# Convolution steps reordered: X results on three PSUM banks behind four tiles, products ahead of the step's FFN tiles, two homes for the first partial sums

## What was changed

Three things in the steps, and three in the loads.

- X results take three banks in turn instead of two, and inverse results two instead of three. The ten X results of a step stand behind four tiles instead of three: 3 behind the last FFN tile and 2, 2 and 3 behind the q tiles, instead of 3, 3 and 4 behind the q tiles. Before the first step 12 X results are computed instead of 20; step 0 computes the 18 that make up for it.
- VectorE's order in a step: `combine(s, 0)` directly after `multiply(s, 0)` and before the first FFN tile; `multiply(s, 1)` before the second `y2`; `combine(s, 1)` after the last FFN tile. ScalarE runs each gelu one tile after its FFN tile.
- The partial sums of c = 0 have two homes by the parity of the group for both halves m (before: only for m = 1). The wait for the inverse transforms of the group before therefore moves from c = 0 to c = 1.
- Loads: the forward table waits for 16 normalized tiles; the inverse table is issued 8 weight units later; the 32 reloads of spilled activations (`arow`) are let out one for each FFN tile instead of all at once.

```diff
--- before.py
+++ after.py
@@ -232,14 +232,14 @@
         ta = alloc(SB, "ta", 2 * 4 * GS)
         tb = alloc(SB, "tb", 2 * 4 * GS)
         pr = alloc(SB, "pr", 2 * 4 * 2 * GS)
-        pr1 = alloc(SB, "pr1", 2 * GS)
+        pr1 = alloc(SB, "pr1", 2 * 2 * GS)
         SB.close()
         SK.close()
 
         def prod_part(g, m, c):
 
-            if m == 1 and c == 0 and g % 2 == 1:
-                return pr1[:, :]
+            if c == 0 and g % 2 == 1:
+                return pr1[:, 2 * m * GS:2 * (m + 1) * GS]
             return pr[:, (8 * m + 2 * c) * GS:(8 * m + 2 * c + 2) * GS]
 
 
@@ -407,11 +407,11 @@
         def step_tiles(s):
 
             tiles = [("F", 2 * s, 0), ("F", 2 * s, 1), ("F", 2 * s + 1, 0), ("F", 2 * s + 1, 1)]
-            nx = [0, 0, 0, 0]
+            nx = [3, 3, 2, 3] if s == 0 else [0, 0, 0, 3]
             if s + 1 < 16:
                 tiles += [("Q", s + 1, x) for x in range(3)]
-                nx += [3, 3, 4] if s + 2 < 16 else [0, 0, 0]
-            return list(zip(tiles, nx))
+                nx += [2, 2, 3]
+            return list(zip(tiles, nx if s + 2 < 16 else [0] * 7))
 
         blk = S.enter_context(nc.Block())
 
@@ -436,6 +436,7 @@
                     E.dma_start(out=dskb, in_=d_dskip[g]).then_inc(s_dsk, 16)
             for i in range(8):
                 unit(i)
+            E.wait_ge(s_nrm, 16)
             E.dma_start(out=fwdk[:, :], in_=d_fwd[:, :]).then_inc(s_tab, 16)
             ssm_load(0)
             nk = 1
@@ -447,11 +448,10 @@
                     nk += 1
                 unit(2 * pair)
                 unit(2 * pair + 1)
-            for i in range(UB, UB + 4):
-                unit(i)
-            E.wait_ge(s_win, 16)
-            E.dma_start(out=invt[:, :], in_=d_inv[:, :]).then_inc(s_invt, 16)
-            for i in range(UB + 4, len(units)):
+            for i in range(UB, len(units)):
+                if i == UB + 12:
+                    E.wait_ge(s_win, 16)
+                    E.dma_start(out=invt[:, :], in_=d_inv[:, :]).then_inc(s_invt, 16)
                 unit(i)
 
 
@@ -553,6 +553,8 @@
             for i in range(2):
                 E.wait_ge(s_ast[i], 16 * ROWS_B // 2)
             for r in range(ROWS_B):
+
+                E.wait_ge(s_fmm, 2 * ROWS_B + r)
                 E.dma_start(out=arow[r][:, :], in_=a_sp[r]).then_inc(s_ald, 16)
 
             E.wait_ge(s_fmm, 2 * FC)
@@ -673,8 +675,8 @@
                 if w == 0:
                     n = 4 * g + (r if c < 2 else c)
                     E.wait_ge(s_kvw[n % 3], 160 * (n // 3 + 1))
-                if m >= 2:
-                    E.wait_ge(s_xev, m - 1)
+                if m >= 3:
+                    E.wait_ge(s_xev, m - 2)
                 if c < 2:
                     src = kvw[(4 * g + r) % 3]
                     base = T_DC if r == 0 else T_DS
@@ -685,7 +687,7 @@
                     base = T_SOC if c == 2 else T_SEC
                     terms = [(base + r, src[:, (2 * w + r) * GS:(2 * w + r + 1) * GS])]
                 for x, (t, rhs) in enumerate(terms):
-                    mm = E.matmul(bank(3 + m % 2), table(t), rhs,
+                    mm = E.matmul(bank(3 + m % 3), table(t), rhs,
                                   start=(x == 0), stop=(x == len(terms) - 1))
                 mm.then_inc(s_xmm, 1)
 
@@ -695,31 +697,27 @@
                     E.wait_ge(s_invt, 16)
                 if h == 0:
                     E.wait_ge(s_p, 2 * (4 * g + 3) + m + 1)
-                if n >= 3:
-                    E.wait_ge(s_y2, n - 2)
+                if n >= 2:
+                    E.wait_ge(s_y2, n - 1)
                 for i in range(8):
                     part = prod_part(g, m, i // 2)
                     o = i % 2 * GS + h * 128
-                    mm = E.matmul(bank(5 + n % 3), part[:, o:o + 128],
+                    mm = E.matmul(bank(6 + n % 2), part[:, o:o + 128],
                                   invt[:, i * 512:(i + 1) * 512],
                                   start=(i == 0), stop=(i == 7))
                 mm.then_inc(s_imm, 1)
 
             E.wait_ge(s_kvev, 14 * 16)
             E.wait_ge(s_kev, 160)
-            for i in range(4):
+            for i in range(3):
                 forward(i)
-            row_tile(("Q", 0, 0))
-            for i in range(4, 7):
-                forward(i)
-            row_tile(("Q", 0, 1))
-            for i in range(7, 10):
-                forward(i)
-            row_tile(("Q", 0, 2))
-            for i in range(10, 20):
-                forward(i)
+            m = 3
+            for x in range(3):
+                row_tile(("Q", 0, x))
+                for _ in range(3):
+                    forward(m)
+                    m += 1
             for s in range(16):
-                m = 10 * (s + 2)
                 for i, (t, nx) in enumerate(step_tiles(s)):
                     row_tile(t)
                     if inv_step(s) and i < 4:
@@ -870,7 +868,7 @@
                 if i == 0 and s >= 2:
                     E.wait_ge(s_tb, 2 * (s - 1))
                 E.wait_ge(s_xmm, m + 1)
-                E.copy(xc[s % 2][:, i * GS:(i + 1) * GS], bank(3 + m % 2)).then_inc(s_xev, 1)
+                E.copy(xc[s % 2][:, i * GS:(i + 1) * GS], bank(3 + m % 3)).then_inc(s_xev, 1)
 
             def gelu(r, tj):
                 n = ftile[(r, tj)]
@@ -888,31 +886,27 @@
                     E.wait_ge(s_gelu, n + 1)
                     E.dma_start(out=a_sp[r], in_=ast[r % 2][:, :]).then_inc(s_ast[r % 2], 16)
 
-            for i in range(4):
+            for i in range(3):
                 x_out(i)
-            q_out(0, 0)
-            for i in range(4, 7):
-                x_out(i)
-            q_out(0, 1)
-            for i in range(7, 10):
-                x_out(i)
-            q_out(0, 2)
-            for i in range(10, 20):
-                x_out(i)
+            m = 3
+            for x in range(3):
+                q_out(0, x)
+                for _ in range(3):
+                    x_out(m)
+                    m += 1
             for s in range(16):
-                m = 10 * (s + 2)
-                gelu(2 * s, 0)
-                gelu(2 * s, 1)
-                for (kind, r, x), nx in step_tiles(s)[4:]:
-                    q_out(r, x)
+
+                due = {1: [(2 * s, 0)], 2: [(2 * s, 1)], 3: [(2 * s + 1, 0)], 4: [(2 * s + 1, 1)]}
+                for i, ((kind, r, x), nx) in enumerate(step_tiles(s)):
+                    if kind == "Q":
+                        q_out(r, x)
                     for _ in range(nx):
                         x_out(m)
                         m += 1
-                    if x == 0:
-                        gelu(2 * s + 1, 0)
+                    for t in due.get(i, []):
+                        gelu(*t)
                 if s == 15:
-                    gelu(2 * s + 1, 0)
-                gelu(2 * s + 1, 1)
+                    gelu(2 * s + 1, 1)
             for kind, r in cjobs:
                 gelu(r, 0)
                 gelu(r, 1)
@@ -1123,10 +1117,8 @@
                 E.tensor_add(ta3[:, :, 0:2 * GS], ta3[:, :, 0:2 * GS], ta3[:, :, 2 * GS:4 * GS]
                              ).then_inc(s_td, 1)
                 E.wait_ge(s_td, n + 1)
-                if g > 0 and c == 0 and m == 0:
-                    E.wait_ge(s_imm, 8 * (g - 1) + 4)
-                elif g > 0 and c == 1 and m == 1:
-                    E.wait_ge(s_imm, 8 * g)
+                if g > 0 and c == 1:
+                    E.wait_ge(s_imm, 8 * (g - 1) + 4 * (m + 1))
                 elif n == 1:
                     E.wait_ge(s_kvst, 16 * 16)
                 p2 = prod_part(g, m, c).rearrange("p (r d) -> p r d", r=2)
@@ -1137,25 +1129,25 @@
                 q = qy[:, (4 * g + h) * NOWN + m * 512:(4 * g + h) * NOWN + (m + 1) * 512]
                 E.wait_ge(s_imm, n + 1)
                 E.wait_ge(s_q, 4 * g + h + 1)
-                E.tensor_mul(q, bank(5 + n % 3), q).then_inc(s_y2, 1)
+                E.tensor_mul(q, bank(6 + n % 2), q).then_inc(s_y2, 1)
 
             for s in range(16):
                 iv = inv_step(s)
                 multiply(s, 0)
+                combine(s, 0)
+                ffn_tile(2 * s, 0)
                 q_tile(s)
-                ffn_tile(2 * s, 0)
                 if iv:
                     y2(*iv, 0)
-                combine(s, 0)
                 ffn_tile(2 * s, 1)
+                multiply(s, 1)
                 if iv:
                     y2(*iv, 1)
-                multiply(s, 1)
                 ffn_tile(2 * s + 1, 0)
                 if iv:
                     y2(*iv, 2)
+                ffn_tile(2 * s + 1, 1)
                 combine(s, 1)
-                ffn_tile(2 * s + 1, 1)
                 if iv:
                     y2(*iv, 3)
             for i, (kind, r) in enumerate(cjobs):
```

## The computation

```
xn = layernorm(x)                              # x: (2, 4096, 2048)
q, k, v = xn @ Wq.T + bq, xn @ Wk.T + bk, xn @ Wv.T + bv
q, k = dwconv3(q), dwconv3(k)                  # causal, depthwise, 3 taps
kv = k * v
y  = irfft(rfft(kv, 2L) * rfft(ssm_kernel, 2L))[:L]
y  = (y + kv * D_skip) * q
h  = xn @ W1.T                                 # 2048 -> 8192
a  = gelu(clip(round(h / 0.1), -32768, 32767) * 0.1)
out = x + (y @ Wo.T + bo) + a @ W2.T
```

## Where the time went without the edit

| what | value |
|---|---|
| time, median of 3 | 2186.45 us (2180.06 to 2255.58) |
| profiled execution: time, span of its slowest core | 2205.3 us, 2203.8 us |
| PE busy in that span | 2023.6 us (92%) |
| DVE (VectorE) busy | 896.8 us (41%) |
| ACT (ScalarE) busy | 548.4 us (25%) |
| chain that ended last, share by engine | PE 84%, DMA 6%, ACT 4%, DVE 3% |
| L688, X matmuls: busy, idle before them | 70.6 us, 84.5 us |
| L873, copies of X out of PSUM: count, mean of one | 160, 597 ns |

### One profiled run, no edit

One profiled execution on the slowest core, in us unless ns is written; L12 is line 12 of the kernel. 1 busy time (PEld: TensorE's weight loads), 2 busy tenths in 40 slices (PEclk: granted clock), 3 DMA queues, 4 the chain that ended last, 5 costly groups with the idle time before them and its releaser, 6 DMA issues.

```text
span 2203.8 us, 27692 instructions; the slowest of 8 cores (2161.7 to 2203.8 us)
## 1 busy us (share of the span) xinstructions
PE 2023.6 (92%) x10048; PEld 977.1 (44%) x10048; DVE 896.8 (41%) x1073; ACT 548.4 (25%) x951; POOL 216.5 (10%) x411
## 2 busy tenths in 40 slices
PE   4899999999999997888878878999999999899898
PEld 3544455555555543343434434444444344344343
DVE  6745344533353355757757677323300100100101
ACT  5842333333322233333333333111100000000000
POOL 1000000000000000110100001111111111111110
PEclk9978899999999999999999999999999999999999
DMA  9725555464426629966678545575564654645643
GB/s 258 246 55 110 121 107 114 107 124 111 115 55 105 90 69 133 182 116 138 120 143 153 90 116 83 108 174 77 77 124 77 118 93 77 143 77 77 139 76 96
DMA packets 195618, 253.09 MB, mean 115 GB/s; under 512 B 99104, under 2 KB 117664, under 8 KB 189984
## 3 DMA queue, kind: packets, MB, share of 16 engines
q0 software_dynamic: 58160, 110.69, 35.1%
q1 hardware_dynamic: 132720, 132.25, 21.8%
q10 hardware_dynamic: 4608, 8.39, 1.3%
HBM read 284.33 MB, written 56.62 MB: 155 GB/s over the span
## 4 chain that ended last, share of the span: by engine, by line
PE 84%; DMA 6%; ACT 4%; DVE 3%; issue 2%; POOL 0%; SPq 0%; DVEq 0%; ACTq 0%; POOLq 0%
PE ps L605 31%; PE ps L760 23%; PE ps L663 22%; PE ps L703 3%; DMA sb_ringa<-wv 2%; DMA sb_own<-x_slab 2%; PE ps L627 2%; PE ps L688 2%; DMA sb_ring<-wq 1%; ACT sb_aja L857 1%; ACT sb_aja L865 1%; ACT sb_xc L873 1%; PE ps L591 1%; DMA sb_ring<-w 1%; DMA sb_ring<-w2o 0%
## 5 line engine op out<-in xcount | busy, mean ns | idle before, releaser
L663 PE MATMUL ps<-sb_own,sb_ring 128*128 128x512 bf16 (+1 forms) x2816 | 584.2, 366 | 22.7 <-DVE sb_ub L1083 9.6
L663 PEld LDWEIGHTS ps<-sb_own,sb_ring 128*128 128x128 bf16 x2816 | 276.0, 99 | 320.7 <-issue 35.5
L1178 DVE TENSOR_TENSOR sb_own<-ps,sb_own 128x512 f32<-128x512 f32 x32 | 22.1, 692 | 513.2 <-PE ps L760 506.6
L760 PE MATMUL ps<-sb_own,sb_a 128*128 128x512 bf16 x1024 | 223.6, 379 | 0.0
L760 PE MATMUL ps<-sb_ring,sb_a 128*128 128x512 bf16 x1024 | 223.6, 379 | 0.0
L1083 DVE TENSOR_SCALAR sb_ub<-ps 128x512 f32<-128x512 f32 x128 | 88.2, 689 | 204.6 <-PE ps L663 204.6
L760 PEld LDWEIGHTS ps<-sb_ring,sb_a 128*128 128x128 bf16 x1024 | 100.3, 98 | 120.8
L760 PEld LDWEIGHTS ps<-sb_own,sb_a 128*128 128x128 bf16 x1024 | 100.1, 98 | 120.9
L688 PE MATMUL ps<-sb_kvw,sb_fwdk 128*128 128x512 bf16 x240 | 70.6, 385 | 84.5 <-ACT sb_xc L873 82.5
L802 ACT ACTIVATE sb_vv<-ps,sb_bvg 128x512 bf16<-128x512 f32 (+2 forms) x112 | 70.2, 627 | 246.9 <-PE ps L605 246.9
L605 PE MATMUL ps<-sb_low,sb_ring 128*128 128x512 bf16 (+2 forms) x640 | 130.8, 349 | 0.8 <-DVE sb_high L377 0.5
(11 more groups left out here) (105 smaller groups left out, 2223.4 us busy)
## 6 DMA issues: line engine op xcount, KB each, us to landing
sb_ring<-w POOLq DMA_DIRECT2D x128, 256.0 KB, 4.6
kvw_sp<-sb_wout SPq DMA_DIRECT2D x16, 1280.0 KB, 5.9
sb_ring<-w2o POOLq DMA_DIRECT2D x80, 256.0 KB, 4.5
sb_own<-w2o POOLq DMA_DIRECT2D x80, 256.0 KB, 4.4
khat_sp<-sb_kvw SPq DMA_DIRECT2D x144, 128.0 KB, 2.5
sb_kh<-khat_sp SPq DMA_DIRECT2D x16, 1024.0 KB, 6.7
sb_xt<-x_slab SPq DMA_DIRECT2D x15, 1024.0 KB, 12.0
sb_kvw<-x_slab SPq DMA_DIRECT2D x10, 1024.0 KB, 13.1
```

The source lines that it names most:

```text
L663: mm = E.matmul(row_bank(t)[:, :e - s], unit_tile(u + h // 8)[:, (h % 8) * 128:(h % 8 + 1) * 128], own3[:, h, s:e], start=(h == 0), stop=( ...
L760: mm = E.matmul(bank(tc), lhs, unit_tile(us[x // 2])[:, (x % 2) * 512:(x % 2 + 1) * 512], start=(ch == 0), stop=(ch == 79))
```

## Timing with the edit

Faster: a run takes 4.4% less time than it did.

| what | before | after |
|---|---|---|
| time, median | 2183.72 us | 2082.95 us (2081.26 to 2094.59) |
| ratio to before | 1 | 0.9555 (95%: 0.9508 to 0.9603) |
| profiled execution: span of its slowest core | 2203.8 us | 2079.7 us |
| PE busy in that span | 2023.6 us (92%) | 1975.9 us (95%) |

The change made the kernel faster by 101 us. The forecast was 2112 us with 2090 as the lower end: the direction and the mechanism hold, the size was too small. In some executions the cores of one half of the chip run longer at a lower granted clock; these, the 2255.58 us of the kernel before among them, are left out of all ratios, so a ratio is not the quotient of two medians.

The account below looks back on a forecast made before the run. The tensor engine sets the pace, slowed by waits for X banks, with VectorE next. Gains of about 30 (plain), 35 (inverse) and 5 us (loads, start), less new weight waits, were summed as 70 to 78: 2112 us, range 2090 to 2140.

Parts of the forecast that it names:

- The main cause: X matmuls waiting for a bank ScalarE must empty: three banks and four tiles remove about 67 of 82.5 us of tensor idle.
- the length of a step with inverse transforms: Convolution steps with inverse transforms: from 41.6 and 38.1 to about 34 us; three pairs give about 35 us.
- the start: Shorter start before step 0, counted together with the spread loads: may add 5 us of gain.
- the plain steps: Convolution steps without inverse transforms: from 30.2 to about 26.5 us; eight with X work give about 30 us.
- The 1 us of waits: Kept per step, 15 us in all, because the last two results behind a q tile may still catch ScalarE's copies.
- VectorE fits: VectorE's busy work, 22.8 us plain and 25.1 with inverses, fits under the tensor engine's 25.6 and 32.3, narrowly in plain steps.
- The way to the other side: VectorE's work with its gaps fills 30 us of a plain step, only inverse steps gain; about 2150 us, no separate chance.

## Afterwards

### Why the prediction was wrong in its size and right in its mechanism

The kernel was forecast to fall from about 2184 to 2112 us, with 2090 to 2140 as the range, because a third bank and a fourth place for the X results would end most of the tensor engine's waits for ScalarE. It fell to 2083 us, 0.9555 of before. The terms of the forecast that are given a size, 30 us for plain steps, 35 for those with inverse transforms and 5 for loads and start, add up to 70 us at most; its 72 lie above that, and no term stands behind the upper end of its 70 to 78.

**The main cause is the one forecast.** The waits of X matmuls for a PSUM bank fell from 82.5 us in 49 places to 6.1 us in 10. With the X results alone put back to two banks and three tiles the 49 waits were there again (80.7 us) and the kernel took 0.9926 of before, so that 3.7 of the 4.5% hang on them. Neither half is the whole: with two banks at the new places it took 0.9713, with three banks at the old places 0.9659. The second home for the first sums is what lets the third bank in: an inverse transform on two banks waits for the product of the one two before it, and with a single home the first combine of a group, ahead of that product on VectorE, waited for the fourth inverse transform. That this would block for good was read from the code and not tried.

The Trainium skill, page "Perfetto Trace Analysis", section "Optimization Strategy", says that the same gap repeating on the engine that should be saturated can mean there is not enough SBUF or PSUM for the next tile. The trace agrees: 49 waits of up to 3.2 us became 10 with one bank more and the results spread.

**The failed step: the length of a step with inverse transforms.** It was forecast to fall from 41.6 and 38.1 to about 34 us, 1.7 above the 32.3 us for which the tensor engine was busy in it. It fell to 30.8. Over six such steps the forecast had 35 us and the trace of one core shows 54.2 us, 19 us more; of the terms that missed, this is the largest. The busy time was taken as what would stay, but it was itself longer for the waits: after the change the same matmuls kept the engine busy for 30.2 us. That is 2.1 of the 3.2 us between 34 and 30.8; the other 1.1 are idle time that the forecast kept and that did not come.

One row of step 8 before shows how the busy time had grown: a q tile of sixteen matmuls that started behind two waits took 3.91 us, where the one before it took 2.48. In the window below, which holds most of that tile, the granted clock (PEclk) is 0.50, which is 1.2 GHz. The rows give start and duration in us.

```profile
1138.76 2.48 PE L663 MATMUL ps<-sb_own,sb_ring 128*128 128x342 bf16 x16
...
1143.47 0.38 PE L688 MATMUL ps<-sb_kvw,sb_fwdk 128*128 128x512 bf16 x1 [1.80 <-ACT sb_xc L873]
1144.55 3.91 PE L663 MATMUL ps<-sb_own,sb_ring 128*128 128x342 bf16 x16 [0.70 <-DVE sb_ub L1083]
```

```profile
core 7: us, PE busy (x) PEld busy (x) DVE busy (x) ACT busy (x) POOL busy (x), PEclk, DMA share, GB/s
...
1144.10:1147.50 3.40, 2.95 (x11) 1.64 (x12) 3.29 (x4) 0.43 (x1) 0.00 (x0) 0.50 0.01 4
```

After the change all of step 8 ran at 1.00, which is 2.4 GHz. What the clock alone costs can be read from the kernel with the X results alone put back, where two steps of the same kind on core 1, 5 and 13, hold the same 5.9 us of waits for X banks. In the first the clock fell once, in the second it did not:

```profile
core 1: us, PE busy (x) PEld busy (x) DVE busy (x) ACT busy (x) POOL busy (x), PEclk, DMA share, GB/s
967.90:1006.10 38.20, 32.20 (x155) 15.52 (x155) 25.35 (x26) 12.61 (x26) 3.17 (x6) 0.96 0.80 134
1241.50:1278.00 36.50, 30.51 (x155) 14.83 (x155) 25.35 (x26) 12.59 (x26) 3.17 (x6) 1.00 0.52 101
```

So about 1.7 of the 2.1 us of busy time were the lower clock. It came with the waits, but not in every step that had them; in the changed kernel no step with inverse transforms shows it. The Trainium skill, page "TensorE: Matmul & The Clock Gate", section "HAM oscillation — how this bites in real kernels", describes a kernel that waits for loads between its bursts of matmuls and starts each burst at the lower clock. The trace agrees in part: here too the clock fell behind waits, but these were for ScalarE and VectorE (1.80 and 0.70 us before the slow tile) and one fall came in a step, not one at each wait.

The rows of before held the better number. The starts of undisturbed groups lie 3.45 us apart for an FFN tile, 1.73 for an inverse transform, 2.32 for a q tile and 0.22 for one of these steps' X results; the first two are read here, in step 8:

```profile
1109.86 3.61 PE L663 MATMUL ps<-sb_own,sb_ring 128*128 128x512 bf16 x16
1113.31 1.89 PE L703 MATMUL ps<-sb_invt,sb_pr 128*128 128x512 bf16 x8
1115.04 3.62 PE L663 MATMUL ps<-sb_own,sb_ring 128*128 128x512 bf16 x16
```

4 x 3.45 + 4 x 1.73 + 3 x 2.32 + 10 x 0.22 = 29.9 us for a step, and 30.8 was measured.

**A term that was too small: the start.** The forecast gave the shorter start and the spread loads 5 us together. The front, from the first X result to step 0, alone fell from 23.0 to 12.1 us on that core: eight of the first twenty X results moved into step 0, and with them the waits among the ten that had followed the last q tile in a row. Step 0 took them in and still fell, from 37.5 to 30.7 us, where 3.7 had been forecast as for any plain step. That hangs on the loads: with the three load edits alone put back the front still took 12.1 us, but step 0 took 37.6 to 40.9.

**A term that was too small in the plain steps.** They were forecast at 26.5 us and took 25.1, with the tensor engine busy throughout; its busy time had been 25.6. The 1 us of waits that was kept for each of them did not come; over all steps 76 of the 82.5 us went, not 67, and the 6.1 us that stay lie in steps 0 and 1 and in those with inverse transforms.

**What was given back.** The shorter front made a new wait. X of step 1 is now finished in step 0, and two pieces of transposed kv may only be loaded after it; they held SyncE's queue for 49.7 us, the filter for step 2 was issued behind them, and steps 1 and 2 took 66.5 us together on the same core, 4.8 more than before, though their forecast was 7.4 less (61 to 71 us on six of the cores, 60 to 67 before). With that filter loaded first, step 2 took 25.1 us, but step 1 then waited 9 to 15 us for a piece, and the time was 0.9545 of before, the same. In these two steps loads set the pace, in either order on that queue. Whether the transposing loads or the DMA engines as a whole are the limit there is not shown.

**VectorE fits, as forecast, but its new order is not why.** It was busy for 23.1 of the 25.1 us of a plain step and did not hold the tensor engine up in the step shown. With its old order put back into the changed kernel the time was 0.9546 of before: no difference. The way to the other side, VectorE filling 30 us of a plain step, did not come in either order.

**The loads gave nothing in sum.** With the three load edits put back the kernel took 0.9544 of before. They shortened step 0 by 7 to 10 us and the FFN rows behind the steps by about 4, and longer steps 1 and 2 (61 to 71 us together, not 51 to 55) took it back.

**What stays open.** With the X results as before the other edits gave 0.7%, 20.7 us by the profiles of one core. Step 0 had 7.9 us of it, the stage that became longer when the load edits were put back, and steps 14 and 15 had 4.5, which came back when VectorE's old order was put into the changed kernel (step 14 took 23.5 to 25.2 us again, not 20.8). The largest part, 11.9 us, lay in the six steps with inverse transforms; the other stages lost 3.6. Before, VectorE's combine waited there for an inverse transform in three places (us in total, times, longest):

```profile
DVE sb_pr L1133 <- PE ps L703: 33.6, 3, 11.2
```

These waits are gone with the X results as before and also with VectorE's old order put back, both of which keep the second home; so the second home is the likely source. Alone it was not run.

### What to carry to other kernels

When a wait on the busiest engine is to be removed, take the time that stays from the spacing of groups that ran without a wait, not from that engine's busy time: busy time was measured with the waits in it and can hold a lower clock that comes with them, here 1.7 us of a step. Where small results queue behind a larger tile whose reader also has other work, one more bank and a more even spread each take a part of the same waits; count them together. And work that is moved later takes along every load that waits for it: follow the queue behind that load before adding up the gain.

### What the runs showed of the hardware that was not expected

Transposing loads can hold their queue for long: twenty of them took 49.72 us on SyncE's queue. It is not an even price; the median is 1.28 us and one took 12.36 (in ns: least, median, most):

```profile
L508 SPq DMA_TRANSPOSE sb_kvw<-kvw_sp x20: 1117/1280/12356, 808.9 to 855.2; - x20
```

A filter load behind them was issued only at 858.77 us, and VectorE could start on it at 870.05. What held the one load is not shown. Moving the filter load ahead of them changed which engine waited but not the time (0.9545 against 0.9555 of before).

One fall of the granted clock to 1.2 GHz made a step of 36.5 us one of 38.2, and of two steps with the same 5.9 us of waits for X banks one had it and the other had not.
